# A decoder layer: the minimum of the mask taken in the context projections, not inside the self-attention

## The chip, the cores and the metric

The kernel runs on one core of one Trainium2 chip. The metric is the device time of one execution in microseconds (us). TensorE (PE) does the matmuls, with PEld for its weight loads; VectorE (DVE), ScalarE (ACT) and GpSimd (POOL) work beside it, and SyncE (SP) issues all the transfers. The engines run their own instruction streams and meet at semaphores.

## The reference

One decoder layer with layer norms ahead of each part: self-attention with normalised queries and keys, cross-attention to a context under a mask, and a small feed-forward net. Cut to what matters:

```python
x = x + attn(layernorm(x))                                   # x: (2, 1024, 512), 16 heads of 64
q, k, v = layernorm(x) @ wq.T, ctx @ wk.T, ctx @ wv.T        # ctx: (2, 2048, 512), 16 heads of 32
a = einsum('bhqd,bhkd->bhqk', q / sqrt(32), k)
a = where(mask[:, None, :, :] == 0, -1e9, a)                 # mask: (2, 1024, 2048) int32
x = x + (softmax(a) @ v) @ wo.T
x = x + ffn(layernorm(x))
```

In the given inputs the mask is one everywhere. The kernel has a fast cross-attention that ignores the mask and an exact one that honours it, and a flag chooses. One term of the flag is the minimum over the whole mask (16.8 MB), which must be known before the cross-attention ends its flag computation.

## The kernel before

The stages run one after the other, with a barrier of all engines between them: layer norm, self-attention, context projections, output and query projection, cross-attention with the flag, exact attention (skipped here), feed-forward.

**Self-attention** (`self_attention`, block from line 354). It runs over 8 pairs of heads and 2 batches, so 16 units u. In a unit PE does the scores (L480) and the values (L491) of 8 blocks j of keys, and between them the projections (L453 to L455) and transposes (L464) for the next unit; the last unit has no next one. ACT takes exponentials (L578), DVE adds them up into `psum_acc` (`add`, L670 and L673), and at the end of the unit PE sums that over the partitions (`sums`, L507) and DVE takes the reciprocal (`invert_sums`, L679). `exps` waits for older adds, because the exponentials lie in two buffers; `scores` waits for exponentials. The mask goes through one buffer `mask_sb` of 512 KB, two tiles a unit, 32 in all: `load_mask` (L379 to L382) on SP waits for the minimum of the tile before, and `mask_minimum` (L686) on DVE stands ahead of the adds of j = 2 and j = 7 and writes one column of `mask_min`.

**Context projections** (`context_projections`, from line 1098). Eight chunks n, four blocks `jc` of 512 context tokens for each of two batches. A chunk's work on PE: keys of four groups into the PSUM banks `ps[0..3]` (L1244 to L1246), values of four token tiles into `ps[4..7]` (L1253 to L1255), and after two of these the norms of the keys by four matmuls with `ones_block` (L1262), again into `ps[0..3]`. ACT splits off the high part of the context of the next chunk (L1185), of the keys (L1189), squares them (L1193), and copies the values (L1197). DVE, in this order: the low part of the next chunk's context (L1215), the low parts of the keys of four groups (L1220), the maxima of the four norms out of `ps[g]` (L1224), and in every second chunk the low part of weights for the next stage (L1227). PE waits for the maximum of group g (`s_top`) before it overwrites `ps[g]` with the next chunk's keys:

```python
                    for g in range(GROUPS):
                        pe.wait_ge(s_top, GROUPS * n + g + 1)
```

SP's order in a chunk is written out by hand: the load of the context two chunks ahead (L1149), in every second chunk weights for the next stage (L1153), the eight stores of keys once the low parts are done (L1157), the four stores of values once they are copied (L1161). After the last chunk SP waits for all transfers, and the barrier and the next stage's first load (L1588) follow.

Of the kernel before, what the change touches and what calls it, by code (L numbers as in the profile page):

```python
# [6 lines left out]
P = 128  # L7
B, N, D = 2, 1024, 512
L = 2048
# [57 lines left out]
def decoder_layer(nc, x, ctxT, mask, wqkv, wo_xwqT, bo, qk_scale, xwkvT, xwoT,  # L67
# [5 lines left out]
    with top:  # L73
# [38 lines left out]
        self_attention(nc, self_sem, x, wqkv, qk_scale, mask, mask_min, attnT_dram, rsum1_dram, ident, ones, ones_block, s_const,  # L112
# [11 lines left out]
        with ExitStack() as weights:  # L124
            wo_xwq = parts(weights, "wo_xwq", EC + DC)
            context_projections(nc, sem, ctxT, xwkvT, k2_dram, v2_dram, ones_block, norm2_k, wo_xwqT, wo_xwq,
                                (first_weights, s_first_w), (first_context, s_first_c))
            output_projection(nc, sem, "b", attnT_dram, [w[:, 0:EC, :] for w in wo_xwq], bo, x, x1_dram,
                              ident, query=([w[:, EC:, :] for w in wo_xwq], q2_dram, ones_block, norm2_q, xwoT, xwo))
# [25 lines left out]
def self_attention(nc, sem, x, wqkv, qk_scale, mask, mask_min, attnT_dram, rsum1_dram, ident, ones, ones_block, s_const,  # L155
                   scratch, flags, flag, load_first):
    with ExitStack() as outer:
# [148 lines left out]
        with ExitStack() as inner:  # L306
            def sb(name, shape, dt=F32):
                return inner.enter_context(nc.sbuf_tensor(name, shape, dt))
# [17 lines left out]
            mask_rows = mask.rearrange("b l t -> (b l t)").rearrange("(m p v) -> m p v", m=MASK_TILES, p=P)  # L326
            mask_sb = sb("mask_sb", [P, B * L * N // (MASK_TILES * P)], mybir.dt.int32)
# [25 lines left out]
            s_mask, s_min = sem("a_mask"), sem("a_min")  # L353
# [5 lines left out]
            def _(sp):  # L359
# [19 lines left out]
                def load_mask(u, k):  # L379
                    if not (isinstance(u, int) and u == 0 and k == 0):  # L380
                        sp.wait_ge(s_min, 2 * u + k)
                    sp.dma_start(mask_sb[:], mask_rows[2 * u + k]).then_inc(s_mask, 16)  # L382

                def body(p, first, last):
                    u = 2 * p
                    spread(u, p, 0)
                    load_mask(u + 1, 0)
                    store(u, p, 0)
                    load_mask(u + 1, 1)
                    if not last:  # L390
                        sp.wait_ge(s_whi, p + 2)
                        sp.wait_ge(s_wlo, p + 2)
                        load_next(p)
                    spread(u + 1, p, 1)
                    if not last:
                        load_mask(u + 2, 0)
                    store(u + 1, p, 1)
                    if not last:
                        load_mask(u + 2, 1)
# [8 lines left out]
                for k in range(2):  # L408
                    load_mask(0, k)
# [222 lines left out]
            def _(dve):  # L632
# [53 lines left out]
                def mask_minimum(u, k):  # L686
                    dve.wait_ge(s_mask, 32 * u + 16 * k + 16)
                    dve.tensor_reduce(mask_min[:, bass.ds(2 * u + k, 1)], mask_sb[:].bitcast(mybir.dt.uint32), AX_X,
                                      ALU.min).then_inc(s_min, 1)

                def body(p, first, last):
                    for b in range(2):
# [4 lines left out]
                        for j in range(1, TT):  # L697
                            if j == 4 and not f0:
                                quotient(u - 1)
                            if j in (2, 7):  # L700
                                mask_minimum(u, j // 4)
# [396 lines left out]
def context_projections(nc, sem, ctxT, xwkvT, k2_dram, v2_dram, ones_block, norm2_k, ahead_dram, ahead,  # L1098
                        first_weights, first_context):
# [4 lines left out]
    with ExitStack() as ctx:  # L1104
# [28 lines left out]
        s_ahead, s_ahi, s_alo = sem("c_ahead"), sem("c_ahi"), sem("c_alo")  # L1133
        block = ctx.enter_context(nc.Block())
# [4 lines left out]
        def _(sp):  # L1139
# [3 lines left out]
            sp.dma_start(c_raw[1][:], ctxT[1, 0].rearrange("(c q) t -> q c t", q=P)).then_inc(s_raw[1], 16)  # L1143
            with sp.Fori(0, CH) as jc:
                for b in range(B):
# [9 lines left out]
                    for g in range(GROUPS):  # L1155
                        for i, part in enumerate((k_hi, k_lo)):
                            sp.dma_start(k2_dram[GROUPS * b + g, i].rearrange("h q t -> (h q) t")  # L1157
                                         [:, bass.ds(jc * HALF, HALF)], words(part[:, g, :])).then_inc(s_kst, 16)
                    sp.wait_ge(s_v, 4 * n + 8)
                    for t in range(4):  # L1160
                        sp.dma_start(v2_dram[GROUPS * b:GROUPS * (b + 1)].rearrange("g q t e -> t q g e")[4 * jc + t],  # L1161
                                     v_sb[:, t, :].rearrange("p (g e) -> p g e", e=P)).then_inc(s_vst, 16)
            sp.wait_ge(s_kst, 128 + 128 * B * CH)
# [39 lines left out]
        def _(dve):  # L1203
            dve.nop().then_inc(s_alo, 1)
# [6 lines left out]
            with dve.Fori(0, CH) as jc:  # L1211
                for b in range(B):
# [3 lines left out]
                                      ALU.subtract).then_inc(s_lo, 1)  # L1216
                    dve.wait_ge(s_kst, 128 * n + 128)
                    for g in range(GROUPS):
                        dve.wait_ge(s_khi, GROUPS * n + g + 1)
                        dve.tensor_tensor(k_lo[:, g, :], ps[g][:], k_hi[:, g, :].bitcast(F32),  # L1220
                                          ALU.subtract).then_inc(s_klo, 1)
                    for g in range(GROUPS):
# [935 lines left out]
```

## Time and profile before

| | us |
|---|---|
| median of three timed runs | 1999.77 (1992.76 to 2004.16) |
| profiled execution, its own time | 1986.58 |
| span of the profiled execution | 1984.8 |
| PE busy in the span | 1774.6 (89%) |
| DVE busy | 1360.0 (69%) |
| ACT busy | 1087.9 (55%) |
| mean granted clock of TensorE | 0.959 of full speed |

The stages in the span, by the first and last matmuls: layer norm and the first projections up to about 85 us, self-attention to 845, context projections 873 to 1065, output and query projection from 1082, then the cross-attention and the feed-forward. The profiled execution is the fastest of those shown, 13 us below the median. A busy PE is not PE at its peak: matmuls are pipelined and their ends are modelled, so the start of the next one tells more than the length of one.

### The profile page before, as it was taken

The numbers are of one execution on the slowest core, as the hardware profiler recorded it, in microseconds if no ns is written. First come the engines' busy times: TensorE is split into PE (matmuls) and PEld (weight loads), VectorE is DVE, ScalarE is ACT, GpSimd is POOL, SyncE is SP. The second block draws the span as 40 slices with busy tenths as digits, with TensorE's granted clock in tenths as the row PEclk, the third lists the DMA queues.
The fourth block names the chain that finished last, engine by engine and source line by source line (L and its number), as shares of the span: only waits on it lengthen the run. The fifth ranks groups of instructions, "written<-read, shape, count | busy, mean of one in ns | idle before, by whom it ended". The sixth has DMA issues, their size and how long they took to land. (4 is left out here: it accounts for less than half of the span.)

```text
span 1984.8 us, 34358 instructions
## 1 busy us (share of the span) xinstructions
PE 1774.6 (89%) x13008; PEld 1066.5 (54%) x13008; DVE 1360.0 (69%) x1364; ACT 1087.9 (55%) x1365; POOL 145.4 (7%) x102
## 2 busy tenths in 40 slices
PE   4799999999999999949996998699999999999586
PEld 4666666666666666437775777233333333333364
DVE  6366666666666666733333554599999999999585
ACT  2355555555555555523333222588888888888233
POOL 1111111111111111000000120000000000000000
PEclk8899999999999999969998999799999999999797
DMA  3001111111111111335557352502202202200411
GB/s 128 11 22 59 43 59 42 58 42 58 42 58 42 58 42 59 107 138 192 185 185 237 99 199 75 218 7 93 96 7 97 93 7 96 92 9 10 137 62 64
DMA packets 89586, 165.24 MB, mean 83 GB/s; under 512 B 9648, under 2 KB 42928, under 8 KB 86384
## 3 DMA queue, kind: packets, MB, share of 16 engines
q1 hardware_dynamic: 89456, 163.50, 24.3%
q8 instruction: 82, 1.34, 0.3%
q14 instruction: 48, 0.39, 0.1%
HBM read 108.82 MB, written 54.66 MB: 82 GB/s over the span
## 5 line engine op out<-in xcount | busy, mean ns | idle before, releaser
L1460 ACT ACTIVATE d_p<-d_sc 128x1024 f32<-128x1024 f32 x512 | 497.2, 1023 | 95.2 <-PE d_sc L1374 91.5
L1485 DVE TENSOR_TENSOR d_acc<-d_acc,d_p 128x2048 f32<-128x2048 f32 x192 | 440.0, 2292 | 14.2 <-ACT d_p L1460 5.4
L578 ACT ACTIVATE probs<-sc_ps 128x1024 f32<-128x1024 f32 x256 | 248.6, 1022 | 108.7 <-PE sc_ps L480 89.1
L1387 PE MATMUL d_ops<-d_p,d_v 128*32 128x512 f32 x2048 | 273.6, 606 | 12.1 <-DVE d_o L1490 12.1
L491 PE MATMUL o_ps<-probs,qkv 128*64 128x512 f32 x1024 | 247.7, 605 | 0.0
L673 DVE TENSOR_TENSOR pacc<-pacc,probs 128x1024 f32<-128x1024 f32 x192 | 225.9, 1220 | 14.6 <-ACT probs L578 14.6
L453 PE MATMUL m_ps<-w_hi,xnT_hi 128*128 128x384 f32 x512 | 180.3, 352 | 20.9 <-DVE klo L658 8.5
L561 ACT ACTIVATE sq<-m_ps 128x256 f32<-128x256 f32 x128 | 49.3, 385 | 236.3 <-PE m_ps L455 236.3
L454 PE MATMUL m_ps<-w_lo,xnT_hi 128*128 128x384 f32 x512 | 173.9, 340 | 0.0
L455 PE MATMUL m_ps<-w_hi,xnT_lo 128*128 128x384 f32 x512 | 173.8, 340 | 0.0
L637 DVE TENSOR_REDUCE ss<-sq 128x8 f32<-128x512 f32 x64 | 43.8, 685 | 171.3 <-ACT qkv L562 171.3
L1374 PE MATMUL d_sc<-d_qhi,d_khi 32*128 32x512 f32 x1024 | 130.2, 498 | 34.3 <-ACT d_p L1460 22.4
L426 POOL TENSOR_TENSOR nrm<-ss,half 128x8 f32<-128x8 f32 x64 | 104.9, 1640 | 655.7 <-DVE ss L637 646.0
L453 PEld LDWEIGHTS m_ps<-w_hi,xnT_hi 128*128 128x128 f32 x512 | 98.0, 191 | 64.5 <-issue 51.0
L1374 PEld LDWEIGHTS d_sc<-d_qhi,d_khi 32*128 32x128 f32 x1024 | 49.4, 182 | 144.5 <-ACT d_p L1460 130.4
L491 PEld LDWEIGHTS o_ps<-probs,qkv 128*64 128x64 f32 x1024 | 62.2, 136 | 117.8 <-issue 117.5
L480 PE MATMUL sc_ps<-qhi,khi 64*128 64x512 f32 x512 | 115.0, 446 | 2.0 <-ACT probs L578 2.0
L1374 PE MATMUL d_sc<-d_qhi,d_klo 32*128 32x512 f32 x1024 | 104.1, 393 | 0.0
L1374 PE MATMUL d_sc<-d_qlo,d_khi 32*128 32x512 f32 x1024 | 103.9, 393 | 0.0
L480 PE MATMUL sc_ps<-qlo,khi 64*128 64x512 f32 x512 | 101.0, 391 | 0.0
L480 PE MATMUL sc_ps<-qhi,klo 64*128 64x512 f32 x512 | 100.6, 389 | 0.0
L454 PEld LDWEIGHTS m_ps<-w_lo,xnT_hi 128*128 128x128 f32 x512 | 98.2, 192 | 0.0
(184 smaller groups left out, 2704.9 us busy)
## 6 DMA issues: line engine op xcount, KB each, us to landing
mask_sb<-mask SPq DMA_DIRECT2D x32, 512.0 KB, 4.6
r_bc<-rsum_dram SPq DMA_DIRECT2D x32, 256.0 KB, 3.9
attnT_dram<-o_sb SPq DMA_DIRECT2D x16, 512.0 KB, 3.1
k_dram<-c_khi SPq DMA_DIRECT2D x32, 256.0 KB, 2.8
k_dram<-c_klo SPq DMA_DIRECT2D x32, 256.0 KB, 3.0
v_dram<-c_v SPq DMA_DIRECT2D x32, 256.0 KB, 2.9
boraw<-attnT_dram SPq DMA_DIRECT2D x8, 1024.0 KB, 8.5
d_khi<-k_dram SPq DMA_DIRECT2D x8, 1024.0 KB, 5.6
```

The source lines that it names most:

```text
L426: pool.tensor_tensor(nrm[:, k % 2, :], ss[:, k % 2, :], half8[:], ALU.pow).then_inc(s_nrm, 1)
L453: pe.matmul(m[:, 0:W3], xnT_hi[:, c, tok], w_hi[:, c, :], start=(c == 0), stop=False)
L454: pe.matmul(m[:, 0:W3], xnT_hi[:, c, tok], w_lo[:, c, :], start=False, stop=False)
L455: last = pe.matmul(m[:, 0:W3], xnT_lo[:, c, tok], w_hi[:, c, :], start=False, stop=(c == DC - 1))
L480: last = pe.matmul(sc_ps[f][:, h * HALF:(h + 1) * HALF], k_st[par][own, keys], q_st[par][own, q], start=(c == 0), stop=(c == 2))
L491: last = pe.matmul(o_ps[64 * h:64 * h + 64, q], qkv[par][:, j, 2 * P + 64 * h:2 * P + 64 * h + 64], probs[j % 2][f][:, h * HALF:(h + 1) * ...
L578: act.activation(probs[j % 2][f][:], sc_ps[f][:], ACT.Exp, scale=DH ** -0.5).then_inc(s_pr, 1)
L673: dve.tensor_tensor(acc[:], acc[:], probs[j % 2][f][:], ALU.add).then_inc(s_acc, 1)
L1374: last = pe.matmul(slot[:, (h % 2) * HALF:(h % 2 + 1) * HALF], k[par][own, j * P:(j + 1) * P], q[par][own, f * HALF:(f + 1) * HALF], start ...
L1387: last = pe.matmul(o_ps[32 * h:32 * h + 32, :], v_sb[par][:, j, 32 * h:32 * h + 32], probs[s % NP][:, h * HALF:(h + 1) * HALF], start=(j = ...
L1460: act.activation(probs[s % NP][:, pair * 2 * HALF:(pair + 1) * 2 * HALF], sc_ps[group(par, s, pair) % NS][:], ACT.Exp, scale=DK ** -0.5).t ...
L1485: dve.tensor_tensor(acc[f][:], acc[f][:], probs[s % NP][:], ALU.add).then_inc(s_acc, 1)
```

## The change

The mask's tiles, their loads, the reduces and the semaphores leave the self-attention. In the context projections each of the eight chunks takes four tiles, in two buffers with a semaphore each. SP loads tiles 0 and 1 of the first chunk at the stage's start, tiles 2 and 3 of a chunk behind the stores of its keys, and tiles 0 and 1 of the next chunk behind the stores of its values (after the last chunk those of chunk 0 once more, which nobody reduces); each load waits for the reduce that frees its buffer. DVE reduces tiles 0 and 1 between the low part of the context and the low parts of the keys, and tiles 2 and 3 between the low parts of the keys and the maxima of the norms. At the end SP waits for the mask's loads too.

```diff
             o_sb = sb("o_sb", [P, N])
             rden_sb = sb("rden_sb", [P, HALF])
             r_bc = sb("r_bc", [P, N])
-            mask_rows = mask.rearrange("b l t -> (b l t)").rearrange("(m p v) -> m p v", m=MASK_TILES, p=P)
-            mask_sb = sb("mask_sb", [P, B * L * N // (MASK_TILES * P)], mybir.dt.int32)
 
             sc_ps = [inner.enter_context(nc.psum_tensor(f"sc_ps{f}", [P, 2 * HALF], F32)) for f in range(NH)]
             o_ps = inner.enter_context(nc.psum_tensor("o_ps", [P, N], F32))
...
             s_ost = sem("a_ost")
             s_dst = sem("a_dst")
             s_rb, s_quot = sem("a_rb"), sem("a_quot")
-            s_mask, s_min = sem("a_mask"), sem("a_min")
             block = inner.enter_context(nc.Block())
 
 
...
                     sp.wait_ge(s_quot, u + 1)
                     sp.dma_start(attnT_dram[b, p], o_sb[:]).then_inc(s_ost, 16)
 
-                def load_mask(u, k):
-                    if not (isinstance(u, int) and u == 0 and k == 0):
-                        sp.wait_ge(s_min, 2 * u + k)
-                    sp.dma_start(mask_sb[:], mask_rows[2 * u + k]).then_inc(s_mask, 16)
-
                 def body(p, first, last):
                     u = 2 * p
                     spread(u, p, 0)
-                    load_mask(u + 1, 0)
                     store(u, p, 0)
-                    load_mask(u + 1, 1)
                     if not last:
                         sp.wait_ge(s_whi, p + 2)
                         sp.wait_ge(s_wlo, p + 2)
                         load_next(p)
                     spread(u + 1, p, 1)
-                    if not last:
-                        load_mask(u + 2, 0)
                     store(u + 1, p, 1)
-                    if not last:
-                        load_mask(u + 2, 1)
 
                 def load_next(p):
 
...
                 sp.wait_ge(s_whi, 1)
                 sp.wait_ge(s_wlo, 1)
                 load_weights(sp, 1)
-                for k in range(2):
-                    load_mask(0, k)
                 body(0, True, False)
                 with sp.Fori(1, PAIRS - 1) as p:
                     body(p, False, False)
...
                     dve.wait_ge(s_rb, 32 * (u + 1))
                     dve.tensor_tensor(o_sb[:], o_sb[:], r_bc[:], ALU.mult).then_inc(s_quot, 1)
 
-                def mask_minimum(u, k):
-                    dve.wait_ge(s_mask, 32 * u + 16 * k + 16)
-                    dve.tensor_reduce(mask_min[:, bass.ds(2 * u + k, 1)], mask_sb[:].bitcast(mybir.dt.uint32), AX_X,
-                                      ALU.min).then_inc(s_min, 1)
-
                 def body(p, first, last):
                     for b in range(2):
                         u = 2 * p + b
...
                         for j in range(1, TT):
                             if j == 4 and not f0:
                                 quotient(u - 1)
-                            if j in (2, 7):
-                                mask_minimum(u, j // 4)
                             if nxt and j == 5:
                                 normalise(u + 1, 1 - b, 3)
                             add(u, b, j, first)
...
         s_ksq = sem("c_ksq")
         s_norm, s_top = sem("c_norm"), sem("c_top")
         s_ahead, s_ahi, s_alo = sem("c_ahead"), sem("c_ahi"), sem("c_alo")
+        TILES = MASK_TILES // CHUNKS
+        mask_rows = mask.rearrange("b l t -> (b l t)").rearrange("(n k p v) -> n k p v", n=CHUNKS, k=TILES, p=P)
+        mask_sb = [sb(f"c_mask{i}", [P, B * L * N // (MASK_TILES * P)], mybir.dt.int32) for i in range(2)]
+        s_mask, s_min = [sem(f"c_mask{i}") for i in range(2)], sem("c_min")
         block = ctx.enter_context(nc.Block())
 
 
...
             sp.nop().then_inc(s_vst, 64)
             sp.dma_start(w_raw[1][:], xwkvT[1].rearrange("(c q) e -> q c e", q=P)).then_inc(s_w[1], 16)
             sp.dma_start(c_raw[1][:], ctxT[1, 0].rearrange("(c q) t -> q c t", q=P)).then_inc(s_raw[1], 16)
+            for k in range(2):
+                sp.dma_start(mask_sb[k][:], mask_rows[0, k]).then_inc(s_mask[k], 16)
+
+            def load_masks(n, k, following):
+
+                for i in range(2):
+                    sp.wait_ge(s_min, TILES * n + k + i + 1)
+                    sp.dma_start(mask_sb[i][:], mask_rows[following, (k + 2 + i) % TILES]).then_inc(s_mask[i], 16)
+
             with sp.Fori(0, CH) as jc:
                 for b in range(B):
                     n = B * jc + b
...
                         for i, part in enumerate((k_hi, k_lo)):
                             sp.dma_start(k2_dram[GROUPS * b + g, i].rearrange("h q t -> (h q) t")
                                          [:, bass.ds(jc * HALF, HALF)], words(part[:, g, :])).then_inc(s_kst, 16)
+                    load_masks(n, 0, n)
                     sp.wait_ge(s_v, 4 * n + 8)
                     for t in range(4):
                         sp.dma_start(v2_dram[GROUPS * b:GROUPS * (b + 1)].rearrange("g q t e -> t q g e")[4 * jc + t],
                                      v_sb[:, t, :].rearrange("p (g e) -> p g e", e=P)).then_inc(s_vst, 16)
+                    load_masks(n, 2, (n + 1) % CHUNKS)
+            for i in range(2):
+                sp.wait_ge(s_mask[i], 16 * (MASK_TILES // 2 + 1))
             sp.wait_ge(s_kst, 128 + 128 * B * CH)
             sp.wait_ge(s_vst, 64 + 64 * B * CH)
             for b in range(B):
...
 
         @block.vector
         def _(dve):
+            def mask_minimum(n, k):
+                dve.wait_ge(s_mask[k % 2], 16 * (TILES // 2 * n + k // 2) + 16)
+                dve.tensor_reduce(mask_min[:, bass.ds(TILES * n + k, 1)], mask_sb[k % 2][:].bitcast(mybir.dt.uint32), AX_X,
+                                  ALU.min).then_inc(s_min, 1)
+
             dve.nop().then_inc(s_alo, 1)
             for i in range(2):
                 dve.wait_ge(s_whi, i + 1)
...
                     dve.wait_ge(s_hi, n + 2)
                     dve.tensor_tensor(c_lo[1 - b][:], c_raw[1 - b][:], c_hi[1 - b][:].bitcast(F32),
                                       ALU.subtract).then_inc(s_lo, 1)
+                    for k in range(2):
+                        mask_minimum(n, k)
                     dve.wait_ge(s_kst, 128 * n + 128)
                     for g in range(GROUPS):
                         dve.wait_ge(s_khi, GROUPS * n + g + 1)
                         dve.tensor_tensor(k_lo[:, g, :], ps[g][:], k_hi[:, g, :].bitcast(F32),
                                           ALU.subtract).then_inc(s_klo, 1)
+                    for k in range(2, TILES):
+                        mask_minimum(n, k)
                     for g in range(GROUPS):
                         dve.wait_ge(s_norm, GROUPS * n + g + 1 + GROUPS)
                         dve.tensor_reduce(norm2_k[:, b, bass.ds(jc, 1), g], ps[g][:], AX_X, ALU.max).then_inc(s_top, 1)
```

## Rows read from the trace of the kernel before

**Rows 1.** Stretches: from:to, length; busy PE, PEld, DVE, ACT, POOL; clock, DMA, GB/s.
```profile
145.00:845.00 700.00, 686.59 (x3981) 427.27 (x3979) 479.24 (x603) 369.75 (x533) 88.48 (x54) 1.00 0.17 55
...
872.86:898.73 25.87, 25.36 (x101) 20.24 (x101) 9.77 (x10) 8.85 (x13) 0.00 (x0) 0.92 0.45 165
...
922.51:946.29 23.78, 23.28 (x102) 18.69 (x100) 7.47 (x9) 8.56 (x13) 0.00 (x0) 1.00 0.65 209
```

**Rows 2.** Waits from 145 to 805 us: waiter, releaser, total us, times, longest.
```profile
DVE mask_min L688 <- DMA mask_sb<-mask: 35.4, 13, 3.1
...
PE m_ps L453 <- DVE rden_sb L679: 7.5, 13, 0.6
...
PE m_ps L453 <- DVE klo L658: 2.8, 14, 0.2
```

**Rows 3.** Timeline of DVE in a steady unit: start, us, what, [idle before, releaser].
```profile
438.55 1.22 DVE L688 TENSOR_REDUCE mask_min<-mask_sb 128x1024 uint32 x1 [2.57 <-DMA mask_sb<-mask]
...
444.52 2.36 DVE L673 TENSOR_TENSOR pacc<-pacc,probs 128x1024 f32<-128x1024 f32 x2 [0.70 <-ACT probs L578]
```

**Rows 4.** Timeline of all engines in the last unit, 826 to 844 us.
```profile
826.16 1.22 DVE L688 TENSOR_REDUCE mask_min<-mask_sb 128x1 f32<-128x1024 uint32 x1 [6.00 <-DMA mask_sb<-mask]
...
828.62 4.43 ACT L578 ACTIVATE probs<-sc_ps 128x1024 f32<-128x1024 f32 x4 [4.30 <-DVE pacc L673]
829.70 0.50 PE L480 MATMUL sc_ps<-qhi,khi 64*128 64x512 f32 x2 [1.35 <-ACT probs L578]
...
830.84 0.50 PE L480 MATMUL sc_ps<-qhi,khi 64*128 64x512 f32 x2 [0.18 <-ACT probs L578]
...
840.91 2.35 DVE L673 TENSOR_TENSOR pacc<-pacc,probs 128x1024 f32<-128x1024 f32 x2
...
843.32 1.07 PE L507 MATMUL m_ps<-pacc,ones 128*32 128x512 f32 x8 [1.01 <-DVE pacc L673]
```

**Rows 5.** Durations (ns, min/median/max), mask reduces, norm maxima; landing of the mask loads.
```profile
L688 DVE TENSOR_REDUCE mask_min<-mask_sb x32: 1206/1215/1222, 92.3 to 839.8; 128x1024 uint32 x24, 128x1 f32<-128x1024 uint32 x8
DMA to landing us min/median/max: 3.3/4.6/6.3
...
L1224 DVE TENSOR_REDUCE norm_k<-c_ps x32: 680/686/692, 891.8 to 1060.1; 128x512 f32 x32
```

**Rows 6.** Timeline of the context projections: the chunk from 922.51 us.
```profile
922.51 0.39 PE L1244 MATMUL c_ps<-c_hi,c_whi 128*128 128x512 f32 x1
...
934.22 0.69 DVE L1220 TENSOR_TENSOR c_klo<-c_ps,c_khi 128x512 fp32r<-128x512 f32 x1 [2.03 <-ACT c_khi L1189]
...
939.06 0.51 SPq L1157 DMA_DIRECT2D k_dram<-c_klo  x1
...
939.38 2.50 DVE L1224 TENSOR_REDUCE norm_k<-c_ps 128x512 f32 x4 [4.47 <-PE c_ps L1262]
...
946.29 0.39 PE L1244 MATMUL c_ps<-c_hi,c_whi 128*128 128x512 f32 x1
```

**Rows 7.** Landing of this chunk's eight key stores; issue and landing, next value store, context load.
```profile
DMA to landing us min/median/max: 2.4/3.0/3.3
...
L1161 SPq DMA_DIRECT2D v_dram<-c_v x1: 565/565/565, 949.0 to 949.0; - x1
...
DMA to landing us min/median/max: 4.3/4.3/4.3
...
L1149 SPq DMA_DIRECT2D c_raw<-ctxT x1: 585/585/585, 949.9 to 949.9; - x1
...
DMA to landing us min/median/max: 6.9/6.9/6.9
```

**Rows 8.** Timeline from the last stores of values to the next stage's first matmul.
```profile
1066.14 2.32 SPq L1161 DMA_DIRECT2D v_dram<-c_v  x4
...
1071.66 1.02 SPq L1588 DMA_DIRECT2D boraw<-attnT_dram  x2
...
1081.58 0.76 PE L1764 MATMUL bo_ps<-wo_xwq_hi,bohi 128*128 128x512 f32 x1 [16.23 <-DVE bolo L1636]
```

More of the change, by code:

```diff
@@ L110, in self_sem @@
             return self_sems[-1]
-        self_attention(nc, self_sem, x, wqkv, qk_scale, mask, mask_min, attnT_dram, rsum1_dram, ident, ones, ones_block, s_const,
+        self_attention(nc, self_sem, x, wqkv, qk_scale, attnT_dram, rsum1_dram, ident, ones, ones_block, s_const,
                        scratch, flags, flag[0], load_first)
@@ L126, in decoder_layer @@
             context_projections(nc, sem, ctxT, xwkvT, k2_dram, v2_dram, ones_block, norm2_k, wo_xwqT, wo_xwq,
-                                (first_weights, s_first_w), (first_context, s_first_c))
+                                (first_weights, s_first_w), (first_context, s_first_c), mask, mask_min)
             output_projection(nc, sem, "b", attnT_dram, [w[:, 0:EC, :] for w in wo_xwq], bo, x, x1_dram,
@@ L152, in decoder_layer, with self_attention @@
         feed_forward(nc, sem, attn2T_dram, xwo, x1_dram, ident, ones, ffn_tiles, s_ffn, out)
-def self_attention(nc, sem, x, wqkv, qk_scale, mask, mask_min, attnT_dram, rsum1_dram, ident, ones, ones_block, s_const,
+def self_attention(nc, sem, x, wqkv, qk_scale, attnT_dram, rsum1_dram, ident, ones, ones_block, s_const,
                    scratch, flags, flag, load_first):
@@ L1098, in context_projections @@
 def context_projections(nc, sem, ctxT, xwkvT, k2_dram, v2_dram, ones_block, norm2_k, ahead_dram, ahead,
-                        first_weights, first_context):
+                        first_weights, first_context, mask, mask_min):
     CH = L // HALF
```

## The prediction, made blind

> **What bounds the kernel now.** I read the table by stretches first, because the change touches two stages only. In the self-attention the TensorE is busy 686.6 of 700 us at full clock, and in the context projections a chunk of 23.78 us holds 23.28 us of PE work [rows 1]. So in both stages time is gained or lost only where PE stands still. The waits of the steady pairs of heads come next [rows 2]: VectorE waits 35.4 us for the mask tile, in 13 places, yet PE's own waits in the same 660 us are 7.5 us for the reciprocal of the sums and 2.8 us for the low part of the keys, neither of them released by a mask. One mask wait followed along its engine shows why [rows 3]: DVE stands 2.57 us for the mask and reduces it in 1.22 us, and the add that follows ends in time, since the next add already waits 0.70 us for the exponentials. PE never notices. **The removed DVE work (32 x 1.22 us) and the removed waits are hidden in the steady state**, and count as zero there. The one place where they are not hidden is the last (pair, batch) unit, which has no projection for a next unit to fill PE [rows 4].
>
> **What is removed: the tail of the self-attention.** In the last unit DVE waits 6.00 us for its mask tile, the adds come late, the exponentials wait 4.30 us for them, and PE stands 1.35 and 0.18 us. At its end the second mask sits ahead of the last two adds, and the sums of exponentials start 1.01 us late [rows 4]. Without masks the adds follow the exponentials as in a steady unit [rows 3], where PE never waits for them, and the last values matmuls end before the sums either way. All after it (reciprocal, store, barrier) follows the sums, so the gain is 1.35 + 0.18 + 1.01 = **-2.5 us**; between 0 (another wait of the same adds) and -2.8 us (start to start instead of idle time).
>
> **What is added in a chunk.** Four reduces of 1.215 us [rows 5] on DVE, and four loads of 512 KB on SP's queue. DVE has the time (7.5 us busy in 23.78 us [rows 1]); what matters is where it stands waiting, and what is queued behind it. The chunk that starts at 922.51 us serves as the clock [rows 6]. The fourth low part of the keys starts at 934.22; SP issues eight stores of keys, the last at 939.06; DVE reads the four maxima of the norms from 939.38 to 941.88; PE starts the next chunk at 946.29, and needs the first maximum by then, because it overwrites the bank that it is read from. Today this margin is over 6 us.
>
> The change puts tiles 2 and 3 on SP right behind the eight stores, and their two reduces on DVE ahead of the maxima. So PE's next chunk now hangs on: last store, landing of tile 3, one reduce, one maximum. The last store is issued at 939.06 and lands 3.3 us later, at 942.4 [rows 7]. How long 1 MB of reads takes when it is issued just behind stores is shown by the context load of the same stage: the last store of values is issued at 949.0 and lands 4.3 us later, at 953.3; the 1 MB load issued at 949.9 lands at 956.8 [rows 7], 3.5 us after it. Two mask tiles are that 1 MB: 942.4 + 3.5 = 945.9. The reduce of tile 3 ends at 945.9 + 1.2 = 947.1, the first maximum 0.69 us later [rows 5] at 947.8, and PE starts at 947.9, with 0.1 us for the handing over, where it started at 946.29: 1.6 us late. I take **1.6 us**: it moves the same bytes in the same stage behind stores of the same queue. Ends: 0, if a tile landed 3.3 us after its own issue, the fastest of the 32 [rows 5]; 2.5, if the two took the whole 6.9 us of the 1 MB load from the issue of tile 2 (about 939.6).
>
> There are eight chunks, so seven starts of a next chunk: 7 x 1.6 = **+11.2 us** (0 to +17.5).
>
> Tiles 0 and 1 of the next chunk are queued behind the stores of values, and their reduces stand ahead of all low parts of the keys. By the same 3.5 us they land about 10 us after the old start of that chunk (956.8 against 946.29 for the context load), are reduced by 11.3, and four low parts at 0.69 us end at about 14; by the PE they end 12.4 us after the chunk's start (934.91 against 922.51), which itself is 1.6 us later now: 14.0. It just fits; counted as zero, and its failure is a rival below. SP's own new waits cost nothing either: before tiles 2 and 3 it waits for reduces that end ahead of the key stores, and before the next chunk's tiles for the reduce that ends at 947.1, while its last store of values goes out at 949.0. Queued behind, the context load and the weights for the next stage move back; they are wanted a chunk later, so 1 MB more ahead of them costs nothing. In the first chunk they are issued ahead of its first matmul, so they are early.
>
> **The end of the stage.** SP loads two tiles of chunk 0 once more behind the last stores of values, and waits for them. Before, the next stage's first load is issued at 1071.66, 3.2 us after SP has issued the last store (1066.14 + 2.32 = 1068.46), and PE's next matmul comes at 1081.58 after 16.23 us of idling that this load heads [rows 8]. Two tiles behind stores land 3.5 us after them: **+3.5 us**, all on the path (ends, with 0.5 us allowed from the landing to the next load: 1.2, if the second tile, issued at 1069.1, lands 3.3 us later; 4.2, if both are there 6.9 us after 1068.5).
>
> The sum is -2.5 + 11.2 + 3.5 = **+12.2 us**. The profiled execution took 1986.58 us with a span of 1984.8 us; it would become 1998.8, a ratio of 1.0061. The three timed runs have a median of 1999.77 us (1992.76 to 2004.16), 13 us above the profiled one. The sum holds for work inside the span, so I add it to the median: **2012 us**.
>
> **Rivals.** *The masks land in time* (not slower). Each tile lands 3.3 us after its issue: tile 3, two issues of 0.58 us [rows 8] behind the last store, is issued near 940.2, lands at 943.5, is reduced by 944.8, and the first maximum is done by 945.5, before 946.29. No start is late; the end costs 1.2 us, the tail gives 2.5: 1999.77 - 1.3 = 1998.5 us. It decides when tile 3 lands before 944.3. Against it: the first of the eight stores lands 2.4 us after its issue and the last 3.3 us [rows 7], so transfers are backed up when the masks come, and the self-attention never puts 2 MB of stores ahead of a mask. The Trainium skill, page DMA: Bandwidth & Descriptors, section Anatomy of one DMA, gives a DMA a fixed 2.0 us and its bytes over 436 GB/s, some 3.2 us for one tile as an estimate; by that rule alone this rival would hold. The fastest mask of the trace, 3.3 us, agrees with it; the median of 4.6 us, behind other transfers, does not [rows 5]. The same page, section Rules for kernel authors, advises to issue a DMA early and to wait late: tiles 2 and 3 are issued late and awaited at once.
>
> *Tiles 0 and 1 come late* (slower still). If they land 2 us later than reckoned, DVE holds the low parts of the keys, the key stores and with them tiles 2 and 3 move back by 2 us, and each start is 3.6 us late: 7 x 3.6 + 3.5 - 2.5 = +26, 2026 us. For it: there is no slack; against it, a later start of the chunk gives the same time back.
>
> *The clock falls in each new pause.* The first chunk, which starts at half clock after the long idle stretch, takes 25.87 instead of 23.78 us [rows 1], 2.1 us more. If every pause did this: 12.2 + 7 x 2.1 = +27, 2027 us. Against it: PE's pause of 1.35 us at 829.70 left the granted clock at 1.00 over 145 to 845 us [rows 1, 4]. The Trainium skill, page TensorE: Matmul & The Clock Gate, section HAM oscillation, describes a kernel that falls to 1.2 GHz in each wait for a DMA; the row at 829.70 does not show that for a pause of this size.
>
> **How the numbers follow.** Forecast (each start 0.6 to 2.4 us late) 0.64, masks in time 0.17, tiles 0 and 1 late 0.12, clock 0.07. A measurement of this kernel tells about 0.5%, 10 us, from no change. Of the forecast's 0.64 about 0.2 lies below +10 us, so slower is 0.44 + 0.12 + 0.07 = 0.63, the same 0.2 + 0.15 = 0.35, faster 0.02, for a gain of 10 us that no row shows. The forecast's own range is 7 x 0.6 + 1.2 - 2.5 to 7 x 2.4 + 4.2 - 2.0, that is +3 to +19; with most of the first rival's case and a few us of scatter between runs it becomes 1997 to 2022.
>
> **What would show it.** In the changed kernel: no idle time of PE before the sums of the last unit, and the steady part of the self-attention as long as before; in the context projections PE idle before the first matmul of a chunk, seven times 1 to 2 us, released by the maximum on DVE, which stands behind a mask reduce that waited for its DMA; and some 3.5 us more between the last store of values and the next stage's first load. It is wrong if those starts show no gap, if the gap is before the norm matmuls instead, or if the self-attention itself gets shorter by more than 3 us.

## The result, and the profile after

The changed kernel takes 2009.7 us against 1997.9 us for the kernel before (medians of nine runs each): a ratio of **1.0059, 95% interval 1.003 to 1.0088**, or +11.8 us. The profiled execution took 2013.37 us (span 2011.6), 26.8 us more than the profiled one of before; why these two lie so much further apart than the medians is told below (runs before_again and b_port).

The self-attention first. Waits of TensorE from 145 to 805 us in the changed kernel (waiter, releaser, total us, times, longest), and from the timeline the last matmuls that sum the exponentials:

```profile
PE m_ps L437 <- DVE rden_sb L663: 7.4, 13, 0.6
PE m_ps L437 <- DVE klo L642: 2.8, 14, 0.2
...
840.14 1.06 PE L491 MATMUL m_ps<-pacc,ones 128*32 128x512 f32 x8
```

The steady units wait as before [rows 2], although VectorE lost 13 mask waits of 35.4 us there. The sums of the last unit start at 840.14 without any idle time in front, where they started at 843.32 behind 1.01 us of it [rows 4].

The waits of TensorE from 860 to 1110 us, and three stretches of the context projections (columns as in [rows 1]): the first chunk, the chunk that answers to the one in [rows 1], and all behind the first:

```profile
PE c_ps L1247 <- DVE c_lo L1209: 27.4, 1, 27.4
PE bo_ps L1767 <- DVE bolo L1639: 20.0, 1, 20.0
PE c_ps L1247 <- DVE norm_k L1227: 9.5, 7, 1.6
PE c_ps L1265 <- ACT c_ksq L1187: 3.9, 8, 0.5
...
868.60:896.40 27.80, 25.84 (x100) 20.29 (x101) 12.51 (x12) 10.34 (x15) 0.00 (x0) 0.91 0.64 227
922.12:947.55 25.43, 23.59 (x101) 18.61 (x101) 11.96 (x14) 8.26 (x14) 0.00 (x0) 1.00 0.85 278
896.40:1073.08 176.68, 165.10 (x700) 130.28 (x700) 88.89 (x94) 64.00 (x94) 0.00 (x0) 1.00 0.81 263
```

There are seven new waits for the norm maxima, one at every start of a next chunk. (The waits for `c_ksq`, 3.9 us, are in the kernel before as well.) The chunk of 23.78 us has become one of 25.43 us, at a granted clock of 1.00 in both. Its timeline on SP, VectorE and PE, with the landing (us, min/median/max) of its eight key stores and then of its two mask loads:

```profile
938.83 0.50 SPq L1147 DMA_DIRECT2D k_dram<-c_klo  x1
939.59 1.12 SPq L1132 DMA_DIRECT2D c_mask<-mask  x2
...
944.34 2.55 DVE L1200 TENSOR_REDUCE mask_min<-c_mask 128x1024 uint32 x2 [9.66 <-DMA c_mask<-mask]
946.81 2.47 DVE L1227 TENSOR_REDUCE norm_k<-c_ps 128x512 f32 x4
...
947.55 0.50 PE L1247 MATMUL c_ps<-c_hi,c_whi 128*128 128x512 f32 x1 [1.33 <-DVE norm_k L1227]
...
DMA to landing us min/median/max: 2.4/3.0/4.7
...
DMA to landing us min/median/max: 4.6/5.0/5.3
```

VectorE stands 9.66 us for tile 2. Tile 3, issued at 940.3, lands 5.3 us later, 6.7 us behind the issue of the last key store. The maxima start at 946.81, and PE is released 0.7 us later. The last key store lands later too: it took 3.3 us before [rows 7] and takes 4.7 us with reads behind it, while the first six of the eight land as before (2.4 to 3.2 us in either kernel). The end of the stage, from the last stores of values to the next stage's first matmul:

```profile
1073.88 2.35 SPq L1152 DMA_DIRECT2D v_dram<-c_v  x4
1076.52 1.41 SPq L1132 DMA_DIRECT2D c_mask<-mask  x2
1083.15 1.02 SPq L1591 DMA_DIRECT2D boraw<-attnT_dram  x2
...
1093.08 0.76 PE L1767 MATMUL bo_ps<-wo_xwq_hi,bohi 128*128 128x512 f32 x1 [20.00 <-DVE bolo L1639]
```

From the end of the last store's issue (1076.23) to the next load it is 6.9 us, where it was 3.2 [rows 8], and PE stands 20.00 us instead of 16.23.

### The profile page after: what moved, and what is told of

Its sections match the earlier page's. It is cut to its first block and busy times, and to the rows that moved or that the text cites. A ratio compares the mean times of both kernels' runs of the same rounds, so it can differ in the third digit from the quotient of the medians.

```text
span 2011.6 us, 34377 instructions
## 1 busy us (share of the span) xinstructions
PE 1784.2 (89%) x13008; PEld 1071.1 (53%) x13008; DVE 1369.9 (68%) x1364; ACT 1088.0 (54%) x1365; POOL 141.5 (7%) x102
## 5 line engine op out<-in xcount | busy, mean ns | idle before, releaser
L1390 PE MATMUL d_ops<-d_p,d_v 128*32 128x512 f32 x2048 | 273.5, 606 | 12.2 <-DVE d_o L1493 12.2
L1200 DVE TENSOR_REDUCE mask_min<-c_mask 128x1024 uint32 x32 | 38.9, 1219 | 96.1 <-DMA c_mask<-mask 95.0
```

The source lines that it names most:

```text
L1390: last = pe.matmul(o_ps[32 * h:32 * h + 32, :], v_sb[par][:, j, 32 * h:32 * h + 32], probs[s % NP][:, h * HALF:(h + 1) * HALF], start=(j = ...
```

## The experiments

The table holds all profiles. The first column is the end of the self-attention's last matmul, counted from its first score matmul; then PE's pause, the context projections from first to last matmul, the next pause, and the output projection (us; each is a difference of two instructions of the trace). The times are medians; the ratio is to the kernel before, run on the same chip beside it (12 runs against 35, for e_best against 17, for the last two rows 5 against 9). The rows come from several chips, so their times compare by these ratios alone.

| kernel | self-att. | pause | context | pause | output proj. | time, ratio (interval) |
|---|---|---|---|---|---|---|
| before | 763.7 | 28.5 | 192.5 | 16.2 | 167.2 | 1997.9 |
| before_again | 763.4 | 29.0 | 192.4 | 16.0 | 180.4 | 2000.6, one run |
| after | 760.6 | 27.4 | 204.5 | 20.0 | 179.8 | 2009.7, 1.0059 (1.003–1.0088) |
| after_again | 760.5 | 28.4 | 204.2 | 19.9 | 175.2 | 2010.5, one run |
| e_nomask | 760.5 | 27.2 | 192.9 | 16.2 | 174.1 | 1988.8, one run |
| e_order | 760.5 | 28.4 | 192.5 | 19.8 | 167.0 | 1988.8, 0.9992 (0.997–1.0013) |
| e_early | 760.5 | 28.1 | 192.6 | 19.8 | 174.0 | 1992.6, 0.9997 (0.9976–1.0019) |
| e_end | 760.5 | 28.1 | 203.5 | 16.2 | 166.7 | 1997.2, 1.0038 (1.0017–1.0059) |
| e_both | 760.5 | 27.9 | 192.8 | 16.1 | 167.6 | 1987.0, 0.9982 (0.9959–1.0006) |
| e_short | 760.4 | 27.8 | 200.2 | 20.0 | 173.3 | 2001.7, one run |
| e_short2 | 760.5 | 28.9 | 199.4 | 19.6 | 166.6 | 1992.9, one run |
| e_best | 760.5 | 28.4 | 192.6 | 16.0 | 180.5 | 1997.6, 0.9988 (0.996–1.0016) |
| b_port | 763.7 | 28.2 | 192.5 | 16.2 | 167.2 | 1988.6, 0.9966 (0.9952–0.9979) |
| e_port | 760.7 | 28.2 | 192.3 | 16.3 | 167.0 | 1986.3, 0.9955 (0.9941–0.9969) |

**e_order: the two minima behind the maxima.**

```diff
-                    for k in range(2, TILES):
-                        mask_minimum(n, k)
                     for g in range(GROUPS):
                         dve.wait_ge(s_norm, GROUPS * n + g + 1 + GROUPS)
                         dve.tensor_reduce(norm2_k[:, b, bass.ds(jc, 1), g], ps[g][:], AX_X, ALU.max).then_inc(s_top, 1)
+                    for k in range(2, TILES):
+                        mask_minimum(n, k)
```

> The changed kernel with one edit: on VectorE the two minima of tiles 2 and 3 stand behind the four norm maxima instead of ahead of them. Loads and their places are unchanged. Theory of the prediction (PE's pause of 1.6 us at each chunk's start is only the two minima, waiting for masks that land behind the key stores, standing ahead of the maxima): the row 'c_ps <- DVE norm_k' falls from 9.5 us to under 1, the chunk period from 25.38 back to about 23.8, the time by some 11 us below the changed kernel, to a ratio of 1.000 to 1.001 against the kernel before. Rival (the mask reads themselves slow the stage by sharing the DMA engines with the key stores): the period stays at 25.4 and the ratio at 1.006.

Measured: the waits for the maxima are gone, the context stage takes 192.5 us as before, the ratio is 0.9992. VectorE's and SP's timeline of the same chunk, and the stretch behind the first chunk:

```profile
929.75 1.22 DVE L1200 TENSOR_REDUCE mask_min<-c_mask 128x1024 uint32 x1 [0.20 <-issue]
930.89 2.47 DVE L1221 TENSOR_TENSOR c_klo<-c_ps,c_khi 128x512 fp32r<-128x512 f32 x4
936.44 2.51 DVE L1225 TENSOR_REDUCE norm_k<-c_ps 128x512 f32 x4 [3.08 <-PE c_ps L1265]
942.99 2.47 DVE L1200 TENSOR_REDUCE mask_min<-c_mask 128x1024 uint32 x2 [4.04 <-DMA c_mask<-mask]
...
937.52 0.50 SPq L1147 DMA_DIRECT2D k_dram<-c_klo  x1
938.28 1.12 SPq L1132 DMA_DIRECT2D c_mask<-mask  x2
...
896.00:1062.41 166.41, 162.87 (x700) 130.47 (x698) 89.87 (x95) 64.92 (x95) 0.00 (x0) 1.00 0.86 279
```

The masks still land late (942.99) and VectorE still waits for them; only now nothing that PE needs stands behind that wait. The whole mask flows in this stage, 279 GB/s with all else, and PE loses nothing by it (192.5 us with and without): the rival of contention falls.

**e_early: the loads ahead of the key stores.**

```diff
+                    load_masks(n, 0, n)
                     sp.wait_ge(s_klo, GROUPS * n + GROUPS)
...
-                    load_masks(n, 0, n)
```

> The changed kernel with one edit, on SP alone: the loads of tiles 2 and 3 stand ahead of the wait for k_lo and the eight key stores, not behind them; VectorE's order is unchanged. Theory of the prediction (the pause is the queueing behind the stores): tiles 2 and 3 are issued near the minima of tiles 0 and 1, some 4 us before the key stores, land before the last of them is issued, and the two minima run while PE is still on the values: no wait for c_mask of tiles 2 and 3 that PE feels, period about 23.8, ratio 1.000 to 1.001 against the kernel before. Rival (the order of the minima on VectorE costs 2 x 1.22 us wherever the masks are): the maxima come 2.4 us late all the same and 1.0 to 1.6 us of each pause stay.

Measured: no wait for the maxima either, 192.6 us, ratio 0.9997. In the timeline the same order of minima as in the changed kernel costs nothing, since the loads go out at 928.67, ahead of the stores:

```profile
928.67 1.72 SPq L1132 DMA_DIRECT2D c_mask<-mask  x2
932.44 0.36 SPq L1148 DMA_DIRECT2D k_dram<-c_khi  x1
...
935.52 2.46 DVE L1200 TENSOR_REDUCE mask_min<-c_mask 128x1024 uint32 x2 [3.25 <-DMA c_mask<-mask]
937.89 2.47 DVE L1227 TENSOR_REDUCE norm_k<-c_ps 128x512 f32 x4
```

So neither the order on VectorE nor the place on SP stalls PE alone. It takes the pair: loads queued behind the stores, and work for PE queued behind their minima.

**e_end: no loads that nobody reduces.** The last pass of SP's loop stands outside the loop.

```diff
-            with sp.Fori(0, CH) as jc:
+            def chunks(jc, last):
...
-                    load_masks(n, 2, (n + 1) % CHUNKS)
+                    if not (last and b == B - 1):
+                        load_masks(n, 2, n + 1)
+
+            with sp.Fori(0, CH - 1) as jc:
+                chunks(jc, False)
+            chunks(CH - 1, True)
             for i in range(2):
-                sp.wait_ge(s_mask[i], 16 * (MASK_TILES // 2 + 1))
+                sp.wait_ge(s_mask[i], 16 * (MASK_TILES // 2))
```

> The changed kernel with one edit: the last pass of SP's loop stands outside the loop and does not issue the two loads of chunk 0's tiles that nobody reduces; SP's waits at the stage's end ask for eight loads of each buffer instead of nine. Theory of the prediction: the pauses of the chunks stay (9.5 us of waits for norm_k), and from the last value store's issue to the next stage's first load it is about 4.2 us again instead of 7.5, so 3.3 us less than the changed kernel: ratio about 1.004 against the kernel before. Rival (the next stage starts when the value stores have landed, and the loads are hidden beside them): no gain, 1.006.

Measured: PE's pause behind the stage is 16.2 us again, the seven waits stay, the ratio is 1.0038. PE's waits in e_end, and the end of the stage on SP's queue:

```profile
PE bo_ps L1772 <- DVE bolo L1644: 16.2, 1, 16.2
PE c_ps L1252 <- DVE norm_k L1232: 8.8, 7, 1.4
...
1073.31 2.33 SPq L1152 DMA_DIRECT2D v_dram<-c_v  x4
1078.98 1.01 SPq L1596 DMA_DIRECT2D boraw<-attnT_dram  x2
```

From the end of the last store's issue to the next load it is 3.3 us, where it was 3.2 in the kernel before. The two loads cost 3.7 us (the mean pause over the six profiles with them is 19.84 us, over the eight without 16.15).

**e_both: both edits at once.**

> The changed kernel with both edits: minima of tiles 2 and 3 behind the norm maxima, and no loads of chunk 0's tiles at the end. Theory: the two prices add, 11.2 and 3.3 us, and what is left of the change is the 4.3 us that PE starts the stage earlier: 14.5 us less than the changed kernel, about 3 us less than the kernel before, ratio 0.998 to 0.999. Rival (contention): 1.004 or more.

Measured: context stage and pause as before, the self-attention 3 us shorter, ratio 0.9982 (0.9959 to 1.0006). The prices add; the interval alone doesn't tell it from no change.

**e_nomask: the kernel before with no mask work** (the minimum of the mask is left out; both of its semaphores stay). Beside the minima, the loads are gone from SP's queue and mask_min is filled.

```diff
-                            if j in (2, 7):
-                                mask_minimum(u, j // 4)
...
+                pool.memset(mask_min[:], 1.0)
```

> The kernel before without any minimum of the mask: no loads, no minima, one fill of mask_min with 1.0; the two semaphores of the mask are kept (the minimum of the mask is left out). Theory of the prediction: the loads and minima of the self-attention cost PE only in its last unit, 2.5 us by the prediction and about 3 us by the changed kernel's trace, so the self-attention ends near 841.3 instead of 844.4, and the context stage and its pauses are those of before. If the 1 us that the changed kernel's passage from the self-attention to the context stage is shorter were owed to its two semaphores fewer, that passage is 28.5 us here; if it is scatter, it may lie anywhere between 27.4 and 28.5. Rival (the steady units pay too): an end of the self-attention before 838.

Measured: the self-attention takes 760.5 us, as in every kernel with the mask moved, against 763.7 and 763.4. So the move takes 3.0 us off the self-attention, which is all that the mask cost there. The pause behind it was 27.2 us with the two semaphores kept; over all kernels it lies between 27.2 and 29.0, so the 1.1 us by which the first pair of profiles differs there isn't owed to them.

**e_short: the two late minima over an eighth of the columns** (1024 to a tile; the rest of tiles 2 and 3 is left out).

```diff
+        MASK_V = B * L * N // (MASK_TILES * P)
...
-                dve.tensor_reduce(mask_min[:, bass.ds(TILES * n + k, 1)], mask_sb[k % 2][:].bitcast(mybir.dt.uint32), AX_X,
+                dve.tensor_reduce(mask_min[:, bass.ds(TILES * n + k, 1)], mask_sb[k % 2][:, 0:MASK_V // (8 if k > 1 else 1)].bitcast(mybir.dt.uint32), AX_X,
                                   ALU.min).then_inc(s_min, 1)
```

> The changed kernel with the minima of tiles 2 and 3 taken over an eighth of each tile's columns (the rest of these tiles is left out); all loads are whole. The pause has two parts by the changed kernel's trace: the last mask lands 6.7 us behind the last key store's issue, and its minimum of 1.22 us follows. If both parts count as the prediction had it, the second minimum ends about 1.0 us sooner and the pause shrinks from 1.4 us to 0.3 to 0.5 us, the waits from 9.5 to about 3 us. If only the reads' landing counts, the pause stays over 1.2 us; if only the minima's own time counts, it is gone.

Measured: 5.5 us of waits, seven pauses from 0.36 to 1.38 us. The sum is 4.0 us smaller than in the changed kernel, where 0.93 us of the second minimum (1.22 to 0.29) were saved seven times, 6.5 us. So both parts count, but the saving didn't come through whole. In each chunk the pause equals the time from the last key store's issue to the start of the second minimum, plus this minimum, plus the place of that store against PE, less a constant 6.3 us (what PE still has to do in the chunk, less the first maximum). The place is counted from the end of the second of the four norm matmuls, which run right behind PE's second value tile; the next expectation calls this point the end of the last value tile but two, which ends 0.47 us earlier. That store came 0.4 us ahead of PE in the changed kernel, and in e_short on average 0.07 us ahead: with shorter pauses tiles 0 and 1 are late and hold k_lo.

**e_short2: the same, and the minima of tiles 0 and 1 behind k_lo.**

```diff
-                    for k in range(2):
-                        mask_minimum(n, k)
                     dve.wait_ge(s_kst, 128 * n + 128)
...
+                    for k in range(2):
+                        mask_minimum(n, k)
```

> The kernel of e_short (the minima of tiles 2 and 3 over an eighth of the columns, the rest left out) with one more edit: on VectorE the minima of tiles 0 and 1 stand behind the four k_lo instead of ahead of them. In e_short the seven pauses summed to 5.5 us, between 0.36 and 1.38, where 0.3 to 0.5 each was expected; in each of its chunks the last key store was issued between 0.40 us ahead of and 0.29 us behind the end of PE's last value tile but two, in the changed kernel always 0.33 to 0.42 ahead of it, and the pause less this offset is 0.7 to 1.2 us. Theory (tiles 0 and 1 land so late that their minima hold k_lo and with it the key stores back, once the pause no longer gives them time): now every key store comes 0.4 us ahead, all pauses are 0.3 to 0.5 us, 2 to 3 us in all. Rival (the mask's landing behind the stores scatters by itself): pauses of 0.4 to 1.4 us again, 5 to 6 us in all.

Measured: the waits of PE for the maxima in e_short, then in e_short2:

```profile
PE c_ps L1248 <- DVE norm_k L1228: 5.5, 7, 1.4
```

```profile
PE c_ps L1248 <- DVE norm_k L1228: 5.0, 7, 1.1
```

The theory held by half, and so did the rival. Every last key store came 0.29 to 0.43 us ahead of PE again, but tile 3's minimum started 6.8 to 7.4 us behind that store, where it was 6.7 to 7.2 in e_short, and the pauses ran from 0.33 to 1.12 us. Why the same two reads scatter by 0.6 us stays open.

**e_best: e_both with the minima of tiles 0 and 1 behind k_lo.**

> The kernel of e_both (minima of tiles 2 and 3 behind the norm maxima, no loads of chunk 0's tiles at the end) with the minima of tiles 0 and 1 behind k_lo as well, so that no minimum stands ahead of work that leads to PE's next start. Theory: PE paid nothing for the held k_lo in e_both (no wait for norm_k there), so the time is that of e_both, 0.998 to 0.999 of the kernel before, some 3 us, and the context stage takes 192.5 us. Rival (a held k_lo delays the value stores or the next stage): 1 to 3 us less than e_both.

Measured: context stage 192.6 us, as e_both; ratio 0.9988 (0.996 to 1.0016). In e_both k_lo ran without waiting for ScalarE and its key stores were late, as in e_order's rows above, and PE didn't notice.

**before_again and after_again: the same kernels, profiled once more.**

> The kernel before, profiled a second time, as the measure of what a stretch does without any change. If the 15 us by which the first profiles of before and after differ behind the context stage are scatter, this profile differs from the first one of the same kernel by several us in the output projection, with more or fewer half-clock stretches there; the context stage stays at 192.5 us and the pauses around it at 28.5 and 16.2 us. If they belong to the change, this profile gives 167 us for the output projection again.

> The changed kernel, profiled a second time. Context stage 204.5 us of TensorE work and waits, 9.5 us of waits for the norm maxima, 20.0 us of pause behind it: these belong to the change and come again. The output projection took 179.8 us in the first profile against 167.2 before: if that is scatter, it lies elsewhere now, between 167 and 180; if the change causes it (the stage starts later against the clock's windows), 180 again.

Measured: the stages that the change touches came again within 0.3 us, the pauses around them within 1 us. The output projection did not: 180.4 us in the kernel before, 167.2 the first time. So the 12.6 us by which the first two profiles differ there are no part of the change. The timeline of VectorE and GpSimd shows what differs; first from before:

```profile
1141.45 4.48 DVE L1636 TENSOR_TENSOR bolo<-boraw,bohi 128x2048 fp32r<-128x2048 f32 x2
...
1143.76 6.65 POOL L1626 TENSOR_TENSOR bres<-bres,bbias 128x2048 f32<-128x2048 f32 x1 [4.19 <-DMA bres<-x]
```

and from before_again, with PE's wait that follows:

```profile
1140.18 8.83 DVE L1636 TENSOR_TENSOR bolo<-boraw,bohi 128x2048 fp32r<-128x2048 f32 x2
1142.33 4.54 POOL L1626 TENSOR_TENSOR bres<-bres,bbias 128x2048 f32<-128x2048 f32 x1 [4.04 <-DMA bres<-x]
...
1149.67 0.79 PE L1789 MATMUL bz_ps<-bxThi,wo_xwq_hi 128*128 128x512 f32 x1 [5.56 <-DVE bqlo L1680]
```

Each row of VectorE holds two subtractions; the second started at 1143.65 us in before and at 1142.37 us in before_again. In before GpSimd's addition started 0.11 us after it and lasted 6.65 us instead of 4.54. In before_again the addition started 0.04 us ahead of it, and the subtraction lasted 6.6 us instead of 2.3; PE stood 5.56 us, where it stood 1.2 us in before. Behind that pause PE ran at half clock (columns as in [rows 1]; the 0.50 is the granted clock):

```profile
1149.67:1153.90 4.23, 4.23 (x10) 3.36 (x11) 0.54 (x1) 0.00 (x0) 0.00 (x0) 0.50 0.67 248
```

In these 4.23 us matmuls start 0.43 us apart, behind them 0.23 us, so the ten cost about 2 us more.

In all twelve profiles to that point the output projection took 166.6 to 167.6 us when no subtraction there was over 2.4 us, and 173 to 181 us when one or two lasted 6.6 us. The Trainium skill, page SBUF — State Buffer, section SBUF: two separate sides, says that VectorE with two SBUF inputs and a GpSimd operation take a shared pair of ports for a whole instruction, and that the other blocks fully. The two rows agree: 2.3 + 4.5 = 6.8 us, against 6.6 for the later one.

**b_port and e_port: GpSimd waits for the two subtractions**, in the kernel before and in e_both.

```diff
                 pool.wait_ge(s_res, 16 * (n + 1))
+                pool.wait_ge(s_lo, 2 * n + 2)
                 pool.tensor_tensor(res[:], res[:], bias_bc[:].unsqueeze(1).to_broadcast([P, TC, D]), ALU.add)\
                     .then_inc(s_resb, 1)
```

> The kernel before with one added wait in the output projection, outside the change: GpSimd's addition of the bias to the residual rows waits for VectorE's two bolo subtractions of that chunk. In all twelve profiles so far the output projection took 166.6 to 167.6 us where the longest bolo subtraction there was 2.3 us, and 173 to 181 us where one was 6.6 us; before has both (167.2 and 180.4). Theory (whichever of the two engines starts first holds the other off for its whole operation, and a late subtraction costs PE 4.3 us and a half-clock stretch behind it): no subtraction over 2.4 us in the output projection, 167 us there in the profile, the times of the runs closer together and their median 3 to 8 us under the kernel before, ratio 0.996 to 0.9985. Rival (the half-clock stretches come by themselves, and the long subtraction is their companion): same spread, ratio 1.000.

> The kernel of e_both with the same added wait. Theory: the two gains add, some 3 us of the mask's move and 3 to 8 us of the output projection, ratio 0.994 to 0.997 against the kernel before; context stage 192.5 us, output projection 167 us. Rival (half-clock stretches come by themselves): as e_both, 0.998.

Measured: ratios 0.9966 (0.9952 to 0.9979) and 0.9955 (0.9941 to 0.9969). Both lie in the ranges that the theory gave, and the intervals leave out the rival's 1.000 and 0.998, so the rival (half-clock stretches that come by themselves) falls. The durations of six subtractions (ns, min/median/max) in b_port, and a GpSimd addition that now waits for them:

```profile
L1637 DVE TENSOR_TENSOR bolo<-boraw,bohi x6: 2279/2282/2324, 1106.1 to 1179.6; 128x2048 fp32r<-128x2048 f32 x6
...
1144.75 4.62 POOL L1627 TENSOR_TENSOR bres<-bres,bbias 128x2048 f32<-128x2048 f32 x1 [6.54 <-DVE bolo L1637]
```

The five runs of b_port lie within 1.7 us (1988.05 to 1989.77), where the nine of before beside it span 7.0 and in the first comparison 15.8. A scatter of this size hides 3 us, as in e_both's interval. On one chip and with the scatter gone, e_port's median is 2.3 us under b_port's (1986.29 against 1988.59; the ranges touch by 0.2 us): the mask moved without its two costs is a small gain, as expected. By the ratios e_port beats both kernels, but the larger part of that (b_port's 0.34%) has nothing to do with the mask.

## Why the prediction was right, step by step

- **The last unit's tail**: predicted -2.5 us, measured -3.0 (763.6 to 760.5, and 760.5 without any mask). The place was right: from the last unit's first scores to its sums it is 33.3 and 33.0 us in the two profiles of before, and 30.4 us in both of after and in e_nomask. The size, counted from idle time, was 0.5 us small, just beyond the stated end of -2.8 us.
- **The steady units**: counted as zero, and the waits of PE are the same to 0.1 us.
- **Seven starts of 1.6 us**: predicted +11.2 us. The stage grew by 11.9 us (204.3 against 192.5 over the two profiles of each). The mechanism was right, as e_order and e_early show from its two ends. From start to start the seven chunks grew by 1.5 to 1.9 us each; the profile calls only 9.5 us of the 11.9 a wait for the maxima. That the size came out so well is in part luck: tile 3 was put 6.8 us behind the issue of the last key store and lands 6.7 us behind it, but the prediction reached this as 3.3 us for the store's landing and 3.5 us more for the tile, and the chunk shown has 4.7 and 2.0. Two errors of about 1.4 us, one each way, cancel. Its upper end of 2.5 us a start is a slip: 939.6 + 6.9, one reduce, one maximum and 0.1 us come to 948.5, 2.2 us late.
- **Tiles 0 and 1 just fit**: true in the changed kernel, though without slack of their own: the pause makes room for them. Where it is gone (e_order), they do hold k_lo and the key stores come later, by 1.4 us against PE in the chunk shown (1.0 us behind the end of its second norm matmul instead of 0.4 ahead). The prediction priced such a delay at the same delay of every start; with the maxima no longer behind tile 3 it costs nothing.
- **The end of the stage**: predicted +3.5 us, measured +3.7, and e_end takes it back.
- **The rivals**: masks in time falls: tile 3 lands 6.7 us behind the issue of the last key store, and the point of decision, 944.3, was 5.2 us behind it. The formula that the prediction takes for this rival from the Trainium skill (page DMA: Bandwidth & Descriptors, section Anatomy of one DMA) was measured for transfers issued by GpSimd; the loads here are issued by SyncE. Tiles 0 and 1 late falls for the changed kernel. The rival that the clock falls in each new pause is refuted: the stretch from 896.40 to 1073.08 us, which holds six of the pauses and all that follows the first, has a granted clock of 1.00. A fourth, not on the list, that the mask's reads slow the stage by themselves, falls with e_order.
- **The sum**: -3.0 + 11.9 + 3.7 = +12.6 us, less 0.9 us of a pause that scatters (28.8 against 27.9 us over the two profiles of each), is 11.7; predicted +12.2, and the medians differ by 11.8, with an interval of 6 to 18, so an agreement to a tenth is luck. Adding the sum to the median and not to the one profile was what made the time right: 2012 against 2009.7.

What the prediction did not see is how much two profiles of one kernel differ outside the change. Of the 26.8 us between the first two, 12.6 lie in the output projection and about 4 in the last stage (123.3 and 123.4 us in the two profiles of the changed kernel, 119.3 to 120.8 in all others). Behind a pause of 2.8 us that all 14 profiles have there, the granted clock stays at 1.00 in six of them (119.3 to 119.9 us), is 0.50 for some 3 us in another six (120.4 to 120.8 us), and for some 7 us in the two of the changed kernel (1914.5 to 1921.3 us in the first). Whether that belongs to the change isn't settled: e_short, which has all its loads in the same places, is among the six without, no edit here moved these 4 us alone, and the medians' difference neither needs nor excludes them.

## What to carry to other kernels

The 16.8 MB of loads cost this stage nothing by their bytes (e_order, 192.5 us). They cost by what they were queued behind, and by what was queued behind the instruction that waited for them: look for both ends before you move a load. Then move either end: issue it ahead of the stores, or put the waiting instruction behind everything that the bottleneck needs next. And before two profiles are subtracted, profile the same kernel twice and compare stage by stage, so that the scatter of other stages isn't taken for the change.

## What was not expected of the hardware

Two elementwise operations on different engines, VectorE's subtraction (2.3 us) and GpSimd's addition (4.5 us), excluded each other in the output projection; between the two profiles of before a difference of 0.15 us in their start decided which was late, and where it was VectorE, PE lost 4.3 us and then about 2 us more in a stretch at half clock, 6.5 us in all. And the last of eight stores followed closely by reads landed later: 4.7 us after its issue instead of 3.3 us, with the same seven stores ahead of it; in e_early, with the reads ahead of the stores, it took 2.8 to 4.2 us.
